# State-space layers: pole tables and the residual addition on GpSimd, one root per layer, LayerNorm split between ScalarE and VectorE

## The edit

- While layer l runs, GpSimd makes the table of layer l + 1 in four quarters: the decay by repeated multiplication from one step (`multiply_up`, a copy and seven products, each waiting for the last), then the product with the sines and cosines. ScalarE does the sines by quarters, between its copies, and no exponentials. VectorE's `pole_factors` now waits for GpSimd's products. A decay buffer of a quarter is added, and the Toeplitz buffers go from four to three.
- GpSimd also makes the angles of the table after that, and adds the gated blocks to `hs`; VectorE takes a block's statistics one block later.
- One root and one set of scales per layer, behind the blocks; the 64 tiles are normalised in four units of 16, two by VectorE and two by ScalarE.
- In the stage ahead of the layers the angles of layer 1 move from ScalarE to GpSimd, and some steps of the normalising come later.

```diff
@@ class PolePowers @@
+    def turns_aside(self, pool, l, i):
+        nc = self.nc
+        steps = self.kk[:, :].unsqueeze(1).broadcast_to([P, self.PER, P])
+        nc.gpsimd.tensor_tensor(self.powers[:, l % 2, self.part(i), 1, :], steps, over_last(self.cols[:, 0, l, self.part(i)], P), ALU.mult).then_inc(self.turns_ok, 1)
+    def step_decays(self, act):
+        act.wait_ge(self.cols_ok, 1)
+        nc.scalar.activation(self.base[:, :, :], self.cols[:, 1, :, :], ACT.Exp).then_inc(self.base_ok, 1)
+        nc.scalar.activation(self.rho[:, :, :], self.cols[:, 1, :, :], ACT.Exp, scale=float(P)).then_inc(self.rho_ok, 1)
+    def chunk_trigonometry(self, act, l):
+        nc = self.nc
+        cos, sin = self.cosine[:, l % 2], self.sine[:, l % 2]
         act.wait_ge(self.chunk_in, l + 1)
         nc.scalar.activation(cos, sin, ACT.Abs)
+        act.drain()
+        nc.scalar.activation(cos, cos, ACT.Sin, scale=-TURN, bias=self.quarter[:, :])
+        nc.scalar.activation(sin, sin, ACT.Sin, scale=TURN)
+        act.drain()
+        act.nop().then_inc(self.chunk_ok, 1)
+    def trigonometry(self, act, l, i):
+        nc = self.nc
+        cos, sin = self.powers[:, l % 2, self.part(i), 0, :], self.powers[:, l % 2, self.part(i), 1, :]
+        act.wait_ge(self.reduced, l * self.QUARTERS + i + 1)
+        nc.scalar.activation(cos, sin, ACT.Abs)
         act.drain()
         nc.scalar.activation(cos, cos, ACT.Sin, scale=-TURN, bias=self.quarter[:, :])
         nc.scalar.activation(sin, sin, ACT.Sin, scale=-TURN)
         act.drain()
+        act.nop().then_inc(self.trig_ok, 1)
+    def multiply_up(self, e, on, l, pairs, out):
+        e.wait_ge(self.base_ok, 1)
+        on.tensor_copy(out[:, :, 1], self.base[:, l, pairs])
+        e.drain()
         done = 1
         while done < P - 1:
             more = min(done, P - 1 - done)
+            on.tensor_tensor(out[:, :, done + 1:done + 1 + more], out[:, :, 1:1 + more], over_last(out[:, :, done], more), ALU.mult)
+            e.drain()
             done += more
+    def products(self, e, on, l, i, decay):
+        e.wait_ge(self.trig_ok, l * self.QUARTERS + i + 1)
+        here = self.powers[:, l % 2, self.part(i), :, 1:]
+        size = decay[:, :, 1:].unsqueeze(2).broadcast_to([P, self.PER, 2, P - 1])
+        on.tensor_tensor(here, here, size, ALU.mult).then_inc(self.powers_ok, 1)
@@ embed_tokens @@
+            pool.wait_ge(pw.cols_ok, 1)
+            for i in range(pw.QUARTERS):
+                pw.turns_aside(pool, 1, i)
...
-                if g == 10:
+                if g == 12:
                     row_root(0)
                     embed_root(1)
-                if g == 12:
-                    normalise(0, 0, 20)
+                if g >= 13:
+                    normalise(0, 4 * (g - 13), 4)
+            normalise(0, 12, 8)
             row_root(1)
             embed_root(2)
...
-            for i in range(pw.QUARTERS):
-                pw.turns(act, 1, i)
...
                 if s == 9:
                     variance(1, 0, embed_var)
+                if s == 11:
                     scales(0)
                     embedded(1)
-                if s == 12:
-                    affine(0)
                 if s == 13:
                     variance(2, 0, embed_var)
+                    affine(0)
@@ state_space_layers @@
+    TOEPS = 3
 
     turned = m.sb("turned", [P, SLOTS, 2, HP, P])
-    toep = m.sb("toep", [P, SLOTS, 2 * HP, P])
+    toep = m.sb("toep", [P, TOEPS, 2 * HP, P])
+    decay = m.sb("decay", [P, pw.PER, P])
...
+            def add(l, k):
+                t = slice(BT * k, BT * (k + 1))
+                pool.wait_ge(S["z_read"], l * BLOCKS + k + 1)
+                nc.gpsimd.tensor_tensor(hs[:, t, :].rearrange("p t d -> p (t d)"), hs[:, t, :].rearrange("p t d -> p (t d)"),
+                                        gate[:, k % 2].rearrange("p j a d -> p (j a d)"), ALU.add).then_inc(S["added"], 1)
+
+            for l in range(LAYERS):
+                if l + 1 < LAYERS:
+                    for i in range(pw.QUARTERS):
+                        pw.multiply_up(pool, nc.gpsimd, l + 1, pw.part(i), decay[:, :, :])
+                        pw.products(pool, nc.gpsimd, l + 1, i, decay[:, :, :])
+                        pool.drain()
+                for k in range(BLOCKS):
+                    add(l, k)
+                    if l + 2 < LAYERS and k < pw.QUARTERS:
+                        pw.turns_aside(pool, l + 2, k)
...
-            def root(n):
-                act.wait_ge(S["root_in"], n + 1)
-                t = slice(n % ROUNDS * RT, (n % ROUNDS + 1) * RT)
-                nc.scalar.activation(stat[:, 4, t], stat[:, 3, t], ACT.Sqrt, bias=eps[:, :]).then_inc(S["root_out"], 1)
-            def normalise(dst, src, n, piece):
-                if piece == 0:
-                    act.wait_ge(S["stat_ok"], n + 1)
-                first = n % ROUNDS * RT + piece * PIECE
-                for t in range(first, first + PIECE):
-                    last = nc.scalar.activation(dst[:, t, :], src[:, t, :], ACT.Identity, scale=stat[:, 4, t:t + 1], bias=stat[:, 5, t:t + 1])
+            def root(l):
+                nc.scalar.activation(warm[:, :], eps[:, :], ACT.Sqrt)
+                act.wait_ge(S["root_in"], l + 1)
+                nc.scalar.activation(stat[:, 4, :], stat[:, 3, :], ACT.Sqrt, bias=eps[:, :]).then_inc(S["root_out"], 1)
+            def normalise(l, unit):
+                act.wait_ge(S["stat_ok"], l + 1)
+                for t in range(unit * UT, (unit + 1) * UT):
+                    last = nc.scalar.activation(y[:, t, :], hs[:, t, :], ACT.Identity, scale=stat[:, 4, t:t + 1], bias=stat[:, 5, t:t + 1])
                 last.then_inc(S["norm_ok"], 1)
...
             act.wait_ge(S["parked"], 16)
+            act.wait_ge(S["zeroed"], len(zeroed))
             for l in range(LAYERS):
+                following = l + 1 < LAYERS
                 act.wait_ge(S["rho_ok"], l + 1)
                 damping(l, 0)
                 damping(l, 1)
+                if l and following:
+                    pw.chunk_trigonometry(act, l + 1)
+                    pw.trigonometry(act, l + 1, 0)
                 wout_out(l)
                 for h in (4, 5):
                     for ri in range(2):
                         turn_out(l, h, ri)
-                if l + 1 < LAYERS:
-                    pw.trigonometry(act, l + 1)
+                if not l:
+                    pw.chunk_trigonometry(act, l + 1)
+                    pw.trigonometry(act, l + 1, 0)
+                if following:
+                    pw.trigonometry(act, l + 1, 1)
                 damping(l, 2)
-                for h in (6, 7):
-                    for ri in range(2):
-                        turn_out(l, h, ri)
-                if l + 1 < LAYERS:
-                    if l:
-                        act.wait_ge(S["u_ok"], l * ROUNDS * (RT // PIECE // 2))
-                    pw.decays(act, l + 1, decay)
-                    act.wait_ge(pw.powers_ok, pw.QUARTERS * (l + 2))
+                for ri in range(2):
+                    turn_out(l, 6, ri)
+                if following:
+                    pw.trigonometry(act, l + 1, 2)
+                for ri in range(2):
+                    turn_out(l, 7, ri)
+                if following:
+                    pw.trigonometry(act, l + 1, 3)
                 gelu(l, 0)
                 damping(l, 3)
                 for g in range(1, GROUPS):
                     gelu(l, g)
-                base = l * ROUNDS
                 for k in range(BLOCKS + 1):
                     if k < BLOCKS:
                         turn_y(l, k)
                     if k >= 1:
                         sigmoid(l, k - 1)
-                    if l + 1 < LAYERS:
+                    if following:
                         if k == 2:
                             taps_out(l + 1)
                         if k >= 3:
                             h, ri = divmod(k - 3, 2)
                             turn_out(l + 1, h, ri)
-                        if l + 2 < LAYERS and k < pw.QUARTERS:
-                            pw.turns(act, l + 2, k)
-                        if k == 5:
-                            root(base)
-                        if k >= 6:
-                            normalise(y, hs, base, k - 6)
-                if l + 1 < LAYERS:
-                    normalise(y, hs, base, 3)
+                if following:
                     for ri in range(2):
                         turn_out(l + 1, 3, ri)
-                    root(base + 1)
-                    for piece in range(RT // PIECE):
-                        normalise(y, hs, base + 1, piece)
+                    root(l)
+                    normalise(l, 1)
+                    normalise(l, 3)
...
@@ pole_factors @@
                 p = l % 2
                 cos, sin = pw.cosine[:, p], pw.sine[:, p]
+                dve.wait_ge(pw.powers_ok, pw.QUARTERS * (l + 1))
...
+            def scales(l):
+                dve.wait_ge(S["root_out"], l + 1)
```

(108 more changed lines are left out.)

45 lines of the change are left out of this document (12 added, 33 removed).

## The program it belongs to

```python
for i in range(NLAYERS):                                   # 4 layers, 64 channels, 64 poles
    z = layer_norm(h)                                      # over the 64 channels
    dtA = A * exp(log_dt);  Cd = C * (exp(dtA) - 1) / A    # complex poles
    K = 2 * real(einsum('hn,hnl->hl', Cd, exp(dtA * arange(L))))
    y = gelu(causal_convolution(z, K) + D * z)
    z1, z2 = split(Wout @ y + bout)
    h = h + z1 * sigmoid(z2)
```

## Where the time went without the edit

| what | us |
|---|---|
| time before, median of 3 (2741.59 to 2749.12) | 2744.22 |
| the profiled execution's own time, and its span | 2742.11, 2740.4 |
| stage ahead of the layers, to the first instruction of the layers | 0 to 174.03 |
| third layer: first `into_state` to the first copy of `turn_y` | 473.69 to 545.00 |
| third layer: from there to the last sigmoid's end | to 577.95 |
| third layer: from there to the fourth layer's first `into_state` | to 602.41 |
| fourth layer (makes no table, no LayerNorm): first `into_state` to the first copy of `turn_y` | 602.41 to 655.20 |
| fourth layer: from there to the last sigmoid's end | to 673.67 |

### Profiler output for the unedited kernel

How to read it: one execution, slowest core, us unless ns; L and a number is a source line. 1 busy time by engine, 2 the same in 40 slices (tenths; PEclk the granted TensorE clock), 3 DMA queues, 4 the chain that set the end, 5 groups by cost and what they waited for, 6 DMA issues and landing times. The chain is left out here.

```text
span 2740.4 us, 39577 instructions
## 1 busy us (share of the span) xinstructions
PE 2324.2 (85%) x16583; PEld 1018.4 (37%) x16583; DVE 843.4 (31%) x1519; ACT 1506.4 (55%) x2096; POOL 107.5 (4%) x113
## 2 busy tenths in 40 slices
PE   4635474757498899999999999999999999999666
PEld 3435373746333333333333333333333333333232
DVE  7667676767446400000000001000100000000355
ACT  7645767563243555555565555555555556555432
POOL 7300000000000000000000000000000000000020
PEclk9766777778588999999999999999999999999888
DMA  5320111111000000000000000000000000000001
GB/s 65 30 78 16 32 32 32 32 48 47 18 1 14 1 1 1 1 1 1 1 1 1 1 1 1 1 1 1 1 1 1 1 1 1 1 1 1 5 0 31
DMA packets 57586, 34.50 MB, mean 13 GB/s; under 512 B 21022, under 2 KB 55558, under 8 KB 57158
## 3 DMA queue, kind: packets, MB, share of 16 engines
q1 hardware_dynamic: 54342, 27.05, 3.6%
q0 software_dynamic: 3072, 4.98, 1.9%
HBM read 27.56 MB, written 4.46 MB: 12 GB/s over the span
## 5 line engine op out<-in xcount | busy, mean ns | idle before, releaser
L1971 ACT ACTIVATE sigmoid_attention_sig<-sigmoid_attention_ps_s 128x1024 f32<-128x1024 f32 x1024 | 965.6, 1030 | 692.3 <-PE sigmoid_attention_ps_s L1921 692.3
L1934 PE MATMUL sigmoid_attention_acc<-sigmoid_attention_sig,sigmoid_attention_v 128*64 128x512 f32 x4096 | 928.7, 596 | 0.0
L1934 PEld LDWEIGHTS sigmoid_attention_acc<-sigmoid_attention_sig,sigmoid_attention_v 128*64 128x64 f32 x4096 | 278.5, 137 | 515.5 <-issue 421.5
L1921 PE MATMUL sigmoid_attention_ps_s<-sigmoid_attention_y_hi,sigmoid_attention_x_hi 64*128 64x512 f16 x2048 | 391.6, 379 | 0.7 <-DVE sigmoid_attention_v L2003 0.7
L1921 PE MATMUL sigmoid_attention_ps_s<-sigmoid_attention_y_hi,sigmoid_attention_x_lo 64*128 64x512 f16 x2048 | 388.8, 376 | 0.0
L1921 PE MATMUL sigmoid_attention_ps_s<-sigmoid_attention_y_lo,sigmoid_attention_x_hi 64*128 64x512 f16 x2048 | 388.8, 376 | 0.0
L1980 DVE TENSOR_SCALAR sigmoid_attention_y_hi<-sigmoid_attention_ps_p 128x512 f16<-128x512 f32 x64 | 44.3, 691 | 829.1 <-PE sigmoid_attention_ps_p L1877 829.1
L1921 PEld LDWEIGHTS sigmoid_attention_ps_s<-sigmoid_attention_y_hi,sigmoid_attention_x_hi 64*128 64x128 f16 x2048 | 99.1, 93 | 349.9 <-issue 206.8
L1987 DVE TENSOR_SCALAR sigmoid_attention_v<-sigmoid_attention_ps_p 128x512 f32<-128x512 f32 x48 | 33.2, 692 | 494.1 <-PE sigmoid_attention_ps_p L1894 494.1
L1921 PEld LDWEIGHTS sigmoid_attention_ps_s<-sigmoid_attention_y_hi,sigmoid_attention_x_lo 64*128 64x128 f16 x2048 | 99.9, 94 | 121.0
L1921 PEld LDWEIGHTS sigmoid_attention_ps_s<-sigmoid_attention_y_lo,sigmoid_attention_x_hi 64*128 64x128 f16 x2048 | 100.4, 95 | 60.6
(11 more groups left out here) (427 smaller groups left out, 2307.6 us busy)
## 6 DMA issues: line engine op xcount, KB each, us to landing
state_space_layers_toep<-kernel_rows SPq DMA_DIRECT2D x32, 512.0 KB, 4.6
parked_resid<-all_resid SPq DMA_DIRECT2D x1, 2048.0 KB, 7.2
streams_u<-parked_resid SPq DMA_DIRECT2D x1, 2048.0 KB, 7.9
out_h<-end_turned SPq DMA_DIRECT2D x8, 256.0 KB, 3.2
embed_tokens_rows<-in_rows,embed_tokens_index POOLq DMA_INDIRECT x64, 4.2
streams_w_in<-in_L_attn_Wout SPq DMA_DIRECT2D x8, 32.0 KB, 4.4
streams_b_left<-in_L_attn_bout SPq DMA_DIRECT2D x1, 256.0 KB, 9.0
kernel_rows<-state_space_layers_krow SPq DMA_DIRECT2D x16, 7.9 KB, 1.4
```

The source lines that it names most:

```text
L1921: last = nc.tensor.matmul(ps_s[u % SLOTS][:, h, :], xs[rows, t * P:(t + 1) * P], ys[rows, n % 2, :], start=part == 0, stop=part == 2)
L1934: last = nc.tensor.matmul(acc[h * D:(h + 1) * D, :], v[:, b % 2, j, 2 * hp + h, :], sig[:, u % RING, h, :], start=j == 0 and hp == 0, stop ...
L1971: nc.scalar.activation(sig[:, u % RING, :, :], ps_s[u % SLOTS][:, :, :], ACT.Sigmoid, scale=SCALE / (X_UP * Y_UP)).then_inc(sig_ok, 1)
```

## A guess before measuring

The chain through the layers, not any engine, was taken as the bound. Savings of 48 us (first halves), 28 (blocks) and some 8 (stage ahead), tails hardly moving, were summed as 84 to 90 us: 2656 us predicted, range 2625 to 2695.

## On the chip

Run time went down by 1.5%.

The kernel takes 2704.79 us (median of 4 runs, 2698.10 to 2711.01), beside 2744.41 us for the kernel before: ratio 0.9854, 95% interval 0.9824 to 0.9883. That is 40 us less, where 88 us less were forecast.

| | layer 1 | layer 2 | layer 3 | layer 4 |
|---|---|---|---|---|
| first half, before | 82.97 | 71.34 | 71.31 | 52.79 |
| first half, after | 82.27 | 64.72 | 65.09 | 52.55 |
| blocks, before | 40.71 | 40.69 | 32.95 | 18.47 |
| blocks, after | 30.62 | 30.83 | 24.10 | 17.81 |
| tail, before | 24.46 | 24.49 | 24.46 | |

The account below looks back on a forecast made before the run.

Parts of the forecast that it names:

- the first halves: First matmul to first transposed block: exponentials and products leave ScalarE and VectorE, about 16 us back in three layers, 48 in all.
- GpSimd's speed: A quarter of the table takes 8.5 to 9 us, the table 35, ready some 36 us after the layer starts.
- The strongest way to the other side: GpSimd at half speed or worse: table 30 to 40 us late per layer, VectorE waits in `pole_factors`, time about 2760 us.
- the blocks: First block to last sigmoid, without root and normalising: 8 us back in layer three, some 10 in the first two, 28 in all.
- The tails: Last sigmoid to next layer's matmul: 24.5 us hardly moves; 64 tiles stand behind the blocks, but two engines share them.
- The stage ahead of the layers: Before the first layer: moving the angles out of this stage gives some 8 us.

## Afterwards

### Why the prediction was wrong: GpSimd's work came back as holds on VectorE

**What failed: the first halves** (from a layer's first matmul to the first copy of its transposed blocks). The prediction took the exponentials and products off ScalarE and VectorE, and priced GpSimd only by whether its table came in time; what GpSimd's work costs VectorE stood in the sum as nothing. It expected 48 us back in three layers; 13.5 came back. (The terms of the sum, 48, 28 and 8, add up to 84 us; for the other 4 of its 88 it names none.) While a GpSimd instruction reads SBUF, VectorE's operations with two inputs in SBUF do not proceed until it ends: one that takes 0.69 us alone took 4.20 us under a 4.51 us product. With GpSimd's table left out, VectorE's busy time in the three halves fell from 182.1 to 145.8 us, TensorE's waits for VectorE's carried states from 25.1 to 8.1 us, the halves from 212.1 to 180.6 us, and the kernel from 2704.79 to 2669.11 us. These holds are the main cause that 40 us were gained and not 88: in the halves 31.5 of the 34.5 us missing there. (The profile without the table also began its layers 7.2 us earlier, so the kernel's 35.7 us are not the halves alone.) So a trade of 27.5 us of products for 36.3 us of holds is what the move was for VectorE. Some of the cost goes with TensorE's clock: in the second layer's half it was granted 0.76 with the table and 0.85 without, and was busy 54.66 and 48.78 us for the same matmuls.

On these operations it is the reading that holds. Memsets in place of the table kept GpSimd busy for 149 us, and VectorE's operations stayed at 0.69 us. The Trainium skill (SBUF — State Buffer, Who interferes with whom) states this: a VectorE instruction with two SBUF inputs contends with a GpSimd instruction that reads SBUF, not with one that only writes it. The trace agrees, with 4.20 and 0.69 us. The Trainium skill (SBUF — State Buffer, Terms) has the loser blocked for the whole instruction; with each product cut into eight instructions the mean fell from 2310 to 803 ns, as that says. Writing holds other operations: beside the memsets a VectorE `tensor_scalar` that reads one tensor took 1.27 us in place of 0.43.

**GpSimd's speed.** The product was estimated well (4.5 us). The short dependent steps were put at about 4 us a quarter (3.7 by the prediction's own prices). In the third layer's half the seven took 8.4 us, because they waited for VectorE in turn; those for the layer's first quarter, ahead of its first matmul, took 3.9. In the second and third layers the table was ready 47.2 and 47.6 us after the first matmul, not 36, and 7.3 us before VectorE's pole factors, the operations that need it. That margin came from VectorE's own holds: with the table left out VectorE came to the pole factors after 45.2 and 47.6 us. The strongest way to the other side, a late table, came in part, and nothing waited for it.

**What held: the blocks** (from there to the last sigmoid). Leaving out the root and the normalising between the blocks, with the angles moved, was put at 28 us; the three layers gave 10.1, 9.9 and 8.9. In the second layer's blocks ScalarE's busy time fell from 30.29 to 14.08 us and VectorE's, which gave its addition to GpSimd, from 28.30 to 19.95. No run takes these steps apart, so what each gave stays open.

**The tails** (from the last sigmoid to the next layer's first matmul). They were to stay. They grew by 4.0 and 4.5 us in the first two layers and shrank by 1.2 in the third. The step missed is that the chunks' angles now stand between the statistics and the scales in those two layers; put back behind the first block, the tails fell to 25.22 and 26.18 us. The 0.8 and 1.7 us that remain are not traced.

**The stage ahead of the layers.** 8 us were expected from moving angles off ScalarE. ScalarE's angles there did fall, from 19.0 to 9.5 us, but the term that failed in the halves is missing here too: while GpSimd made its angles in four instructions (7.45 us), one VectorE operation of 0.18 us took 7.91. What this hold cost the stage is not measured, for TensorE's clock differed as well. The layers began at 174.03 us before and at 176.85 after, but at 168.95 to 173.20 in five other runs of the same program up to there; in one of these, at 169.66, the clock between 85 and 115 us was 0.92 and not 0.54. So in these profiles the gain is at most some 5 us, and hidden in the profiled run. That the later places of the normalising ate it was a theory that fell: in the old order the layers began at 175.80 us, at a clock of 0.53.

### What to carry to other kernels

Before elementwise work moves from VectorE to GpSimd, look at what VectorE does meanwhile: each of its operations with two inputs in SBUF can wait for a whole GpSimd instruction that reads SBUF, and where TensorE waits for that operation the kernel pays. Here 36.3 us of such holds made the three halves 31.5 us longer. Put such work beside VectorE operations that read one of their two inputs from PSUM (0.68 us under a product, as alone), or where VectorE waits anyway. That VectorE reads only one tensor is not enough: a `tensor_scalar` was held by memsets. Shorter GpSimd instructions helped where products were cut into pieces of 254 elements, but four of 1024 elements in a row let nothing through until the last had ended. Taking the root and the normalising out from between the blocks paid about what the blocks' rows had said, 28.8 us for 28.

### What the runs showed of the hardware

- The hold works both ways: GpSimd's step over 16 elements took 1470 ns on average where its steps ran beside VectorE's scans, and 223 ns where VectorE's products and GpSimd's steps had to take turns by signals.
- GpSimd's writing holds VectorE too, where VectorE's operation is a `tensor_scalar`: one that reads one tensor took 1.27 us beside memsets and 0.43 without them.
- Four GpSimd instructions in a row, 7.45 us, held one VectorE operation of 0.18 us for 7.91 us.
- TensorE's granted clock in the same program and stretch was 0.54 in one run and 0.92 in another, and the end of that stage differed by 7 us.
